# Accumulating transfers of the last two row tiles of an expert stage, split into column halves

### What is the reference?

```python
x = x + gnn(layernorm(x), edge_index, edge_type_8, ...)          # rows of 1024 f32
h = layernorm(x)
scores = softmax(h @ gate_w.T)
top_scores, sel = top_k(scores, 2)
order = argsort(sel.T.reshape(-1), stable=True)                  # (node, expert) pairs by expert
tok_sorted = order % N
scores_sorted = top_scores.T.reshape(-1)[order]
y = grouped_swiglu(h[tok_sorted], counts, w1, w2, w3)
out = zeros((N, D)).at[tok_sorted].add(y * scores_sorted[:, None])
result = x + out
```

### What was edited?

The transfers of the last two row tiles (25 and 26) into the result become four, one for each column half of 512 columns (2 KB a row). A half is issued when ScalarE has evacuated that half. Both halves of tile 25 wait for the whole transfer of tile 24; each half of tile 26 waits for the same half of tile 25. The halves count on two semaphores that earlier transfers of GpSimd used. Tile 25 is issued after the gated product of tile 26, as it was before.

```diff
+        half_out = pool_moved[GX:GX + 2]
+        HO0 = [16 * (pool_moves[i] + len(range(i, ET, GR))) for i in (GX, GX + 1)]
...
-                sp.wait_ge(ye_out[0], 16 * ((MT + 1) // 2))
-                sp.wait_ge(ye_out[1], 16 * (MT // 2))
+                for i in range(2):
+                    sp.wait_ge(ye_out[i], 16 * len(range(i, MT - 2, 2)))
+                    sp.wait_ge(half_out[i], HO0[i] + 32)
...
+                def add_half(i, c):
+
+                    pool.wait_ge(ye_evac[c], i + 1)
+                    if i == MT - 2:
+                        pool.wait_ge(ye_out[(i - 1) % 2], 16 * ((i - 1) // 2 + 1))
+                    else:
+                        pool.wait_ge(half_out[c], HO0[c] + 16)
+                    nc.gpsimd.indirect_dma_start(
+                        out=out, out_offset=bass.IndirectOffsetOnAxis(ap=add_i[:, i:i + 1], axis=0),
+                        in_=ye[:, i % 2, c * BANK:(c + 1) * BANK], in_offset=None, element_offset=c * BANK,
+                        compute_op=ALU.add).then_inc(half_out[c], 16)
+
...
-                    if i >= 1:
+                    if 1 <= i < MT - 1:
                         add_out(i - 1)
                     if i + 1 < MT:
                         silu(i + 1)
-                add_out(MT - 1)
+                for i in (MT - 2, MT - 1):
+                    for c in range(2):
+                        add_half(i, c)
```

### What does the profiler show before the change?

One profiled execution on the slowest core, in us unless ns is written; L12 is line 12 of the kernel. 1 busy time (PEld: TensorE's weight loads), 2 busy tenths in 40 slices (PEclk: granted clock), 3 DMA queues, 4 the chain that ended last, 5 costly groups with the idle time before them and its releaser, 6 DMA issues. The chain is left out here.

```text
span 1784.1 us, 22190 instructions
## 1 busy us (share of the span) xinstructions
PE 1701.7 (95%) x7896; PEld 1407.2 (79%) x7896; DVE 1098.0 (62%) x1484; ACT 727.1 (41%) x1231; POOL 766.3 (43%) x662
## 2 busy tenths in 40 slices
PE   7999999999999999999999999999889978999996
PEld 5888888888888888888877887878678866787885
DVE  8554666564564243334489999999889887434300
ACT  2315566541331312122166665665521213454453
POOL 1002222215765555601256656555355423555532
PEclk9999999999999999999999999999989977999998
DMA  5336655557234434343598888888745446786753
GB/s 209 95 113 209 189 169 171 176 156 254 84 99 126 141 118 149 113 144 129 186 352 307 299 290 294 282 270 299 265 169 171 166 141 214 191 234 171 179 106 59
DMA packets 140715, 333.94 MB, mean 187 GB/s; under 512 B 19234, under 2 KB 35666, under 8 KB 140608
## 3 DMA queue, kind: packets, MB, share of 16 engines
q0 software_dynamic: 50816, 159.29, 29.4%
q1 hardware_dynamic: 89792, 173.23, 29.0%
HBM read 236.07 MB, written 96.39 MB: 186 GB/s over the span
## 5 line engine op out<-in xcount | busy, mean ns | idle before, releaser
L1402 POOL DMA_INDIRECT gathered<-Y,edge_row x184 | 231.5, 1258 | 183.9 <-PE banks L1571 142.4
L835 ACT ACTIVATE ghi<-gathered,edge_w 128x1024 fp32r<-128x1024 f32 x184 | 211.0, 1151 | 141.6 <-DMA gathered<-Y,edge_row 87.6
L1378 POOL DMA_INDIRECT edge_w<-INV,edge_key x184 | 208.6, 1133 | 119.1 <-DMA edge_w<-INV,edge_key 96.7
L1429 PE MATMUL banks<-whi,xhi 128*128 128x512 f32 x640 | 252.7, 395 | 0.6 <-DVE xlo L1024 0.6
L1201 DVE SCALAR_TENSOR_TENSOR glo<-gathered,edge_w,ghi 128x1024 fp32r<-128x1024 f32 x184 | 235.7, 1281 | 26.4 <-ACT ghi L835 26.0
L1431 PE MATMUL banks<-whi,xlo 128*128 128x512 f32 x640 | 249.8, 390 | 0.0
L1430 PE MATMUL banks<-wlo,xhi 128*128 128x512 f32 x640 | 249.7, 390 | 0.0
L1570 PE MATMUL banks<-ghi,sel 128*128 128x512 f32 x368 | 146.2, 397 | 11.9 <-DVE glo L1201 11.7
L785 ACT ACTIVATE ring_hi<-raw_chunk 128x512 fp32r<-128x512 f32 x112 | 66.5, 624 | 207.5 <-PE banks L1533 152.3
L1571 PE MATMUL banks<-glo,sel 128*128 128x512 f32 x368 | 144.3, 392 | 0.0
L1429 PEld LDWEIGHTS banks<-whi,xhi 128*128 128x128 f32 x640 | 120.6, 188 | 25.3 <-DVE xlo L1024 1.2
(11 more groups left out here) (338 smaller groups left out, 3690.2 us busy)
## 6 DMA issues: line engine op xcount, KB each, us to landing
raw<-in_L_ffn_w SPq DMA_DIRECT2D x24, 1024.0 KB, 10.0
Y<-y_out SPq DMA_DIRECT2D x80, 256.0 KB, 3.3
t_set<-in_L_gnn_weight POOLq DMA_DIRECT2D x64, 256.0 KB, 4.8
TW<-t_set POOLq DMA_DIRECT2D x64, 256.0 KB, 3.8
raw_chunk<-TW SPq DMA_DIRECT2D x64, 256.0 KB, 2.8
w_stage<-in_L_gnn_weight SPq DMA_DIRECT2D x30, 512.0 KB, 5.1
raw_chunk<-in_L_gnn_weight SPq DMA_DIRECT2D x48, 256.0 KB, 2.9
Y<-half_v SPq DMA_DIRECT2D x40, 256.0 KB, 2.2
```

Source lines behind the costliest of these rows:

```text
L835: nc.scalar.activation(ghi[:, t % HR], gath[t % GR][:], ACT.Copy, scale=edge_w[:, t:t + 1]).then_inc(g_hi, 1)
L1378: nc.gpsimd.indirect_dma_start(out=edge_w[:, t:t + 1], out_offset=None, in_=INV, in_offset=bass.IndirectOffsetOnAxis(ap=edge_key[:, t:t + ...
L1402: nc.gpsimd.indirect_dma_start(out=gath[t % GR][:], out_offset=None, in_=Y, in_offset=bass.IndirectOffsetOnAxis(ap=edge_row[:, t:t + 1], a ...
L1429: pe.matmul(psum[slot][:], xhi[:, k, at], whi[h][:, k], start=(k == 0), stop=False)
```

### How long did it take before?

| what | value |
|---|---|
| time, median of 3 runs | 1781.91 us (1781.64 to 1783.59) |
| time of the profiled execution | 1785.86 us |
| its span | 1784.1 us |
| TensorE matmul, busy | 1701.7 us (95%) |
| VectorE, busy | 1098.0 us (62%) |
| ScalarE, busy | 727.1 us (41%) |
| GpSimd, busy | 766.3 us (43%) |
| `DMA result<-ye,add_i` in the chain that ended last | 2% of the span |

### What did the forecast say?

The prediction took a serial tail of GpSimd's last transfers as the bound: four halves with 1.57 us issues and 2.2 us movement, the last landing at 1779.4, 2.1 us under 1781.5; so 1779.8 us, within 1778.3 to 1782.3.

### Faster or slower?

The kernel needs nearly the same time, 0.14% less.

The changed kernel takes 1778.63 us (median of 21 runs, 1775.52 to 1782.65) against 1781.13 us for the kernel before (21 runs, 1778.63 to 1783.59). The ratio is 0.9986, with a 95% interval of 0.9980 to 0.9993: 2.5 us faster, somewhere between 1.2 and 3.6.

What follows compares the result with a forecast made beforehand.

Steps and rivals of the forecast that it cites:

- The way and the mechanism: Serial tail of GpSimd's last transfers: halving cuts movement but doubles issues, ending 2.1 us under 1781.5.
- a half's movement: Tail transfers of tiles 25 and 26: 2.2 us per half, between half (1.8) and the whole (3.6).
- Each of the four issues: GpSimd issuing the halves of tiles 25 and 26: 1.57 us taken for each issue.
- The strongest way to slower: In the tail, each half moves 3.6 us, four in series end at 1783.5; kernel 1784.5 us; slower 0.03.
- full success by bytes: Tail halves move in 1.8 us: gains about 3 us, under the 3.6 us that 0.2% is.
- the last landing: End of the tail: tile 26's right half moves until 1778.9 and lands at 1779.4 us.
- The gap between two issues: GpSimd between a tile's halves: about 0.5 us taken; tile 25's issue near 1767.2 and at 1769.3.
- a half landed: Issue to landing of a half, 4.6 us taken: tile 25's left half from near 1767.2 to 1771.8.
- held by tile 25's right half and by GpSimd about equally: Tile 26's right half in the tail: issues at 1774.8, with both holding it about equally.

### Why was the prediction right?

The forecast was 1779.8 us and 2.1 us faster, within 1778.3 to 1782.3; measured were 1778.63 us and 2.5 us faster (ratio 0.9986, 0.9980 to 0.9993). The way and the mechanism held. The measured gain cannot tell 2.1 us from 3, but the traces can: the stretch that the change shortens shrank by 3.05 us, more than was forecast. The forecast of the time was counted from 1781.91 us, the median of three runs. With 21 runs the kernel before stands at 1781.13, which accounts for 0.8 us of the 1.2 by which the forecast was too high.

**The main cause.** In the kernel before, the end was two whole accumulating transfers in series, those of row tiles 25 and 26: the last could be issued only when the one ahead had landed, and it then took 6.3 us to land itself. The stretch from ScalarE's last evacuation to the end of the program took 11.23 us; with the halves it takes 8.18 us. The 3.05 us have two parts that add up. The last issue comes 1.24 us earlier (1.22 us behind the evacuation, not 2.46). It waits for the right half of the tile ahead, which goes out a little later than the whole did (3.96 us ahead of the last evacuation, not 4.32, because GpSimd issues the left half first) but lands in 4.4 us and not 6.00, so 0.44 us behind that evacuation and not 1.68. And from the last issue to the end it takes 1.81 us less (6.96, not 8.77), since the half lands in 4.4 us where the whole tile took 6.3. The 3.05 us lie inside the interval of the measured gain (1.2 to 3.6 us).

**One split alone gives little.** With only the last tile split, the stretch took 11.55 us and the kernel 1.0002 (0.9993 to 1.0010) of the time before: the wait for the whole tile ahead stays, and the second issue, 1.87 us behind the first, eats what the shorter last piece saves. With only the tile ahead split, it took 10.41 us: the last issue comes earlier, but the last transfer is whole and takes its 8.8 us from issue to end. With both split the second issue costs the end almost nothing: GpSimd issues the left half of the last tile from 1765.74 to 1767.30 us, and until 1766.96 the right half would have had to wait for its counterpart of the tile ahead in any case. With the tile ahead not sent at all and the last one whole, 9.42 us: no wait is left there, and it is still 1.24 us longer than with the halves.

**Movement goes by bytes, issuing does not.** The forecast took 2.2 us for a half's movement, between half of a tile's 3.6 us and all of it. The trace after shows 1.8 to 2.0 us, little more than half. Each of the four issues cost GpSimd 1.56 to 1.57 us, as was taken. The strongest way to slower, a half that moves as long as a whole, did not occur. The forecast also said that full success by bytes would gain about 3 us; the stretch shrank by that.

**The mis-sized terms.** The forecast saved 2.1 us of the tail, the trace 3.05. Set on the clock of the trace after (6.35 us earlier), the forecast had the four issues at 1760.85, 1762.95, 1766.25 and 1768.45 us and the last landing at 1773.05; they came at 1760.68, 1762.56, 1765.74 and 1767.74, and the landing near 1772.1. The gap between two issues was 0.30 us where about 0.5 was taken, and a half landed in 4.3 to 4.4 us where 4.6 was taken; that error enters once in tile 25's halves and once more in tile 26's.

**What held the last issues.** The forecast said that tile 26's right half is held by tile 25's right half and by GpSimd about equally. That was right, though the trace after names ScalarE and "issue" as the releasers. GpSimd's queue gets past the two waits for tile 25's halves at 1765.0 and 1767.0 us, when those land, and the issues follow at 1765.74 and 1767.74, about 0.7 us later, as the last issue of the kernel before followed the landing it waited for (0.78 us). With tile 25's halves left out, the two issues moved up, against the evacuations, by 0.30 us and by a further 0.13 us, and the stretch shrank by 0.5 us in all. So the wait is still there, but all but hidden.

**What the profiled spans don't tell.** The two profiled spans differ by 9.4 us, of which 6.35 us stand ahead of the last evacuation. That point wanders over 9 us among six traces of kernels that have the same code ahead of the two last tiles. Why it does was not followed up.

A condition of all this is that transfers which add to the same rows keep their order. The Trainium skill, "DMA: Bandwidth & Descriptors", section "Rules for kernel authors", says that an accumulating transfer beside another access of the same bytes can lose an addition, and to wait for the earlier one's semaphore. No run here drops that order while both transfers are made.

### What carries over to other kernels?

Where the end of a kernel is a chain of transfers of which each waits for the one ahead, split the last two alike, so that a piece waits for its own counterpart: with one of the two split the gain here was 0.8 us or none, with both 3 us. Each piece more costs the issuing engine a whole issue (1.57 us and 0.30 us between two here). That cost was hidden here only because the engine would have waited for a landing at that time; splits into more than two pieces were not tried. A change of 0.1% is read from the stretch where it acts, between an event ahead of it and the end, and not from two spans.

### What did the runs show of the hardware?

At the end of this kernel an accumulating indirect transfer of 128 rows takes GpSimd 1.57 us to issue whether a row has 4 KB or 2 KB, and its movement takes 3.4 to 3.6 us or 1.8 to 2.0 us. Between the two sizes the landing falls by 1.6 to 1.9 us (from 6.0 and 6.3 in the kernel before to 4.4) for 262,144 bytes: an estimate of 140 to 160 GB/s. Earlier in the expert stage, with other transfers beside them, whole tiles took up to 12.3 us to land.

Movement starts 2.0 to 2.1 us behind the start of the issue, and the landing follows the end of the movement by 0.4 to 0.6 us. The Trainium skill, "DMA: Bandwidth & Descriptors", section "Anatomy of one DMA — SWDGE (gpsimd) path", has a fixed cost of about 2 us, most of it the receipt behind the last byte. The part of a half's landing that is not movement, 4.4 less 2.0, is near that here, but most of it lies ahead of the movement, so the measurement differs from the page in where the time goes.

The time from the end of a wait to the issue behind it depended on which of its waits ended last. Where the wait that stands as a record of its own in GpSimd's queue ended last, the issue came 0.7 to 0.8 us later, whether that wait was for a landing (1774.55 to 1775.33 us in the kernel before) or for ScalarE (1763.78 to 1764.52 in the kernel before with tile 25's transfer left out, where the record lasted 6.78 us from 1757.0, until the evacuation was done):

```profile
L1689 POOLq EVENT_SEMAPHORE  x1: 6777/6777/6777, 1757.0 to 1757.0; - x1
```

In the one case where that record had been passed long before and only the evacuation was missing, the issue came 0.28 us later (1768.16 to 1768.44, with tile 25's halves left out of the changed kernel). The two lags can make the profile name the wrong releaser: in the changed kernel a landing at 1764.98 held the issue at 1765.74, and the profile named the evacuation that ended at 1765.16. By the shorter lag that evacuation alone would have let the issue start at 1765.44.
